# The up part of a feed-forward kernel splits its weights anew in every pass instead of storing the two parts

**Profile.** One profiled execution on the slowest core, in us unless ns is written; L12 is line 12 of the kernel. 1 busy time (PEld: TensorE's weight loads), 2 busy tenths in 40 slices (PEclk: granted clock), 3 DMA queues, 4 the chain that ended last, 5 costly groups with the idle time before them and its releaser, 6 DMA issues. The chain is left out here.

```text
span 2802.1 us, 32181 instructions
## 1 busy us (share of the span) xinstructions
PE 2715.4 (97%) x11640; PEld 2149.4 (77%) x11640; DVE 1543.4 (55%) x2050; ACT 1060.2 (38%) x1605; POOL 156.2 (6%) x206
## 2 busy tenths in 40 slices
PE   8988999997999999999998999999999999999999
PEld 3336887886888887888887788887888888888887
DVE  6978787764455534455533433335546546546444
ACT  4656455553244432234432211112333333333332
POOL 5200010000010000000100000000000000000000
PEclk9999999999999999999999999999999999999999
DMA  8675999999788879788879999999757657657654
GB/s 345 233 300 181 328 330 333 335 314 340 283 302 307 304 266 326 285 310 302 297 266 302 354 356 352 345 354 340 271 210 247 245 209 247 246 206 249 249 201 167
DMA packets 353981, 801.18 MB, mean 286 GB/s; under 512 B 25504, under 2 KB 138144, under 8 KB 348704
## 3 DMA queue, kind: packets, MB, share of 16 engines
q1 hardware_dynamic: 335920, 726.76, 73.2%
q0 software_dynamic: 17088, 59.78, 6.3%
q10 hardware_dynamic: 816, 12.58, 1.1%
HBM read 556.54 MB, written 242.48 MB: 285 GB/s over the span
## 5 line engine op out<-in xcount | busy, mean ns | idle before, releaser
L1650 PE MATMUL ps<-x_hi_P,w_slot 128*128 128x512 f32 x1812 | 711.7, 393 | 35.4 <-ACT p L822 17.5
L1651 PE MATMUL ps<-x_lo_P,w_slot 128*128 128x512 f32 x1812 | 709.5, 392 | 0.0
L1652 PE MATMUL ps<-x_hi_P,w_slot 128*128 128x512 f32 x1812 | 709.0, 391 | 0.0
L1713 PE MATMUL ps<-hh,w_hi 128*128 128x512 f32 x1232 | 480.5, 390 | 7.7 <-DVEq L1364 6.6
L1714 PE MATMUL ps<-hl,w_hi 128*128 128x512 f32 x1232 | 480.1, 390 | 0.0
L1715 PE MATMUL ps<-hh,w_lo 128*128 128x512 f32 x1232 | 480.0, 390 | 0.0
L1650 PEld LDWEIGHTS ps<-x_hi_P,w_slot 128*128 128x128 f32 x1812 | 343.0, 189 | 111.3 <-ACT p L822 18.8
L1652 PEld LDWEIGHTS ps<-x_hi_P,w_slot 128*128 128x128 f32 x1812 | 342.7, 189 | 72.0
L1651 PEld LDWEIGHTS ps<-x_lo_P,w_slot 128*128 128x128 f32 x1812 | 343.2, 189 | 70.7
L1406 DVE TENSOR_TENSOR w_lo<-w_raw,w_hi 128x1408 fp32r<-128x1408 f32 x112 | 181.7, 1622 | 211.4 <-ACT w_hi L897 211.3
L1713 PEld LDWEIGHTS ps<-hh,w_hi 128*128 128x128 f32 x1232 | 231.8, 188 | 56.6 <-issue 7.0
(11 more groups left out here) (187 smaller groups left out, 2641.5 us busy)
## 6 DMA issues: line engine op xcount, KB each, us to landing
w_slot<-whl_dram SPq DMA_DIRECT2D x453, 512.0 KB, 6.0
hl_raw<-h_dram SPq DMA_DIRECT2D x84, 768.0 KB, 7.3
w_raw<-wds_dram SPq DMA_DIRECT2D x64, 704.0 KB, 4.5
h_dram<-hb SPq DMA_DIRECT2D x33, 1280.0 KB, 9.4
whl_dram<-w_hi SPq DMA_DIRECT2D x151, 256.0 KB, 3.4
whl_dram<-w_lo_P SPq DMA_DIRECT2D x151, 256.0 KB, 4.0
w_raw<-wdn SPq DMA_DIRECT2D x48, 704.0 KB, 4.8
w_raw_P<-wgu SPq DMA_DIRECT2D x105, 256.0 KB, 4.1
```

The lines of the kernel that those rows point to most:

```text
L1650: mm(bank, hi[:, w], x_hi[name][:, k, :], start=fresh and k == 0, stop=False, skip_group_check=not fresh)
L1651: mm(bank, hi[:, w], x_lo[name][:, k, :], start=False, stop=False, skip_group_check=not fresh)
L1652: ins = mm(bank, lo[:, w], x_hi[name][:, k, :], start=False, stop=k == KH - 1, skip_group_check=not fresh)
L1713: mm(bank, hi[:, w], hh[stage % 2][:, j, :], start=fresh and j == 0, stop=False, skip_group_check=not fresh)
```

**Old kernel.**

- time, median of 3 runs: 2805.54 us (2802.84 to 2812.71)
- the profiled execution's own time, and its span: 2803.95 us, 2802.1 us
- mean granted TensorE clock: 0.989
- PE (TensorE matmul) busy: 2715.4 us, 97%
- DVE (VectorE) busy: 1543.4 us, 55%
- ACT (ScalarE) busy: 1060.2 us, 38%
- POOL (GpSimd) busy: 156.2 us, 6%
- bytes moved: 801.18 MB, mean 286 GB/s
- matmuls that read `w_slot` (passes 1 to 3): 3 x 1812, from 668.8 to 1949.2 us
- matmuls that read `w_hi` or `w_lo` in the up part (pass 0): 3 x 604, from 231.7 us
- loads `w_slot<-whl_dram`: 453 of 512 KB, median 6.0 us from issue to landing
- stores `whl_dram<-w_hi` and `whl_dram<-w_lo_P`: 151 each of 256 KB, median 3.4 and 4.0 us

**Task.**

```python
def _L0_ffn_ref(x, W_gate, W_up, W_down):  # x: 4096 tokens x 1024
    up = jnp.einsum('td,fd->tf', xf, W_up)       # W_gate, W_up: 2752 x 1024
    gate = jax.nn.silu(jnp.einsum('td,fd->tf', xf, W_gate))
    h = gate * up
    y = jnp.einsum('tf,df->td', h, W_down)       # W_down: 1024 x 2752
    return y.reshape(out_shape)
...
mod = (_silu(L0_c) @ L0_wmod).reshape(L0_c.shape[0], 6, 1, -1)
...
h = _layernorm(x, axis=-1) * (1 + ca) + sa
x = x + ga * _L0_attn_ref(h)                     # softmax over the 2 batch entries
h = _layernorm(x, axis=-1) * (1 + cb) + sb
x = x + gb * _L0_ffn_ref(h, L0_ffn_W_gate, L0_ffn_W_up, L0_ffn_W_down)
```

**Modification.** The high and low parts are stored nowhere any more, and the slot ring is gone. In pass 0 the sums (S1 to S4, not the raw blocks) are stored once, as raw float32, to `wsum_dram`. In passes 1 to 3 each product loads one 256 KB block, a raw one from the input or a raw sum from `wsum_dram`, as soon as the last product that used its place is done; then ACT casts it to the high part and VectorE subtracts to get the low part, as in pass 0 (`w_hi_cast` and `w_lo_part` for all products of the four passes). In pass 0 the low part of a sum, which overwrites it, waits for the sum's store. The last tile (`mixed`) has its own blocks and is reloaded in each pass. Matmuls are the same in number and shape.

```diff
--- before.py
+++ after.py
@@ -76,7 +76,6 @@
                ("P7", 0), ("P7", 1), ("P3", 0), ("P4", 0), ("P4", 1), ("P3", 1)]
 LAST_ORDER = [("P1", 0), ("P1", 1), ("P5", 0), ("P5", 1), ("P6", 0), ("P2", 0), ("P7", 0), ("P2", 1), ("P3", 1),
               ("P4", 0), ("P3", 0)]
-MIXED = ("P1", "P2", "P5", "P3")
 
 
 def order_of(g):
@@ -89,9 +88,10 @@
 POS = {entry: m for m, entry in enumerate(SEQ)}
 M_ALL = len(SEQ)
 M_S = M_ALL // NS
-M_LAST = M_S - len(LAST_ORDER)
 HI_RING = 5
-SLOTS = 9
+W_BLOCK = {"P1": 0, "P2": 1, "P7": 2, "P5": 3, "P4": 3}
+W_SUMS = ("P5", "P6", "P7", "P3")
+MIXED_BLOCK = {"P1": 0, "P2": 1, "P5": 0, "P3": 1}
 AHEAD = 3
 HI_AHEAD = 4
 EARLY = 5
@@ -198,7 +198,6 @@
     w_raw = {pu: sb(f"w_raw_{pu[0]}_{pu[1]}", [KH * P], F32, w_at[pu]) for pu in PAIR_ORDER}
     w_lo = {pu: sb(f"w_lo_{pu[0]}_{pu[1]}", [KH * P], F32R, w_at[pu]) for pu in PAIR_ORDER}
     w_hi = [sb(f"w_hi{r}", [KH * P], F32R, (170 + 2 * r) * K) for r in range(HI_RING)]
-    w_slot = [sb(f"w_slot{r}", [2, KH * P], F32R, (142 + 4 * r) * K) for r in range(SLOTS)]
     p1 = [sb(f"p1_{u}", [T], F32, 2 * K * u) for u in range(2)]
     vv = [sb(f"vv_{u}", [T], F32, 4 * K + 2 * K * u) for u in range(2)]
     ww = sb("ww", [2, T], F32, 8 * K)
@@ -247,7 +246,7 @@
     x2_first = dram("x2_first", [2, P, KD * T])
     x2_dram = dram("x2_dram", [NCH, NGRP, P, KD * GCOLS])
     xr_dram = dram("xr_dram", [NS, 7, NGRP, P, KH * GCOLS])
-    whl_dram = dram("whl_dram", [NTILE, 7, P, 2, KH * P])
+    wsum_dram = dram("wsum_dram", [NTILE, len(W_SUMS), P, KH * P])
     h_dram = dram("h_dram", [NS, 7, P, NPT, T])
     wds_dram = dram("wds_dram", [4, NQ, P, NPT, P])
 
@@ -276,10 +275,9 @@
 
     xp_loaded = {n: sem(f"xp_loaded_{n}") for n in PRODUCTS}
     xhi_ready, x_ready = sem("xhi_ready"), sem("x_ready")
-    w_loaded = {pu: sem(f"w_loaded_{pu[0]}_{pu[1]}") for pu in PAIR_ORDER if pu[0] not in ("P6", "P3") or pu == ("P3", 1)}
-    w_stored = [sem(f"w_stored{r}") for r in range(HI_RING)]
+    w_loaded = {pu: sem(f"w_loaded_{pu[0]}_{pu[1]}") for pu in PAIR_ORDER}
+    w_kept = {pu: sem(f"w_kept_{pu[0]}_{pu[1]}") for pu in PAIR_ORDER if pu[0] in W_SUMS}
     w_sums, whi_ready, w_ready = sem("w_sums"), sem("whi_ready"), sem("w_ready")
-    slot_loaded = [sem(f"slot_loaded{r}") for r in range(SLOTS)]
     prod_done = sem("prod_done")
     n_silu, n_done = sem("n_silu"), sem("n_done")
     p1_copied, v_copied, w_copied = sem("p1_copied"), sem("v_copied"), sem("w_copied")
@@ -319,15 +317,19 @@
 
         return x_count(s, name)
 
-    def held_by_slot(k):
-
-        pairs = len(PAIR_ORDER) // 2
-        if k < pairs:
-            return [max(POS.get((g, u, name), 0) for g in (NPT - 2, NPT - 1)) for name, u in PAIR_ORDER[2 * k:2 * k + 2]]
-        held = [2 * (k - pairs) + i for i in range(2)]
-        return [m for m in range(M_S - HI_RING, M_S) if m % HI_RING in held]
-
-    last_of_slot = {k: max(max(held_by_slot(k)) - M_LAST, 0) for k in range(SLOTS)}
+    def loaded_for(g, u):
+
+        if g < NPT:
+            return tuple(MIXED_BLOCK) if mixed(g, u) else tuple(W_BLOCK)
+        return tuple(name for name, u_ in order_of(g) if u_ == u)
+
+    def loads_count(g, u, name):
+
+        return sum(name in loaded_for(i, u) for i in range(g + 1))
+
+    def last_use(g, u, name):
+
+        return max(POS[(i, u, name)] for i in (g - 2, g - 1) if (i, u, name) in POS)
 
     def sums_count(g, u, which):
 
@@ -378,43 +380,33 @@
             for w in range(WM_RING, NPART - 1):
                 load_part(w)
 
-            def w_source(t, block_of):
-
-                return wgu[t, block_of] if t < NTILE - 1 else wgn[block_of]
-
-            W_BLOCK = {"P1": 0, "P2": 1, "P7": 2, "P5": 3, "P4": 3}
-            MIXED_BLOCK = {"P1": 0, "P2": 1, "P5": 0, "P3": 1}
-
-            def load_w(t, pu):
-
-                sp.dma_start(w_raw[pu][:], w_source(t, (W_BLOCK if t < NTILE - 1 else MIXED_BLOCK)[pu[0]])).then_inc(w_loaded[pu], 16)
+            def load_w(g, u, name):
+
+                t = 2 * (g % NPT) + u
+                if mixed(g, u):
+                    src = wgn[MIXED_BLOCK[name]]
+                elif g >= NPT and name in W_SUMS:
+                    sp.wait_ge(w_kept[(name, u)], 16 * (g % NPT + 1))
+                    src = wsum_dram[t, W_SUMS.index(name)]
+                else:
+                    src = wgu[t, W_BLOCK[name]]
+                sp.dma_start(w_raw[(name, u)][:], src).then_inc(w_loaded[(name, u)], 16)
+
+            def keep_sums(g, u, names):
+
+                for name in names:
+                    sp.wait_ge(w_sums, sums_count(g, u, 1 if name == "P3" else 0))
+                    sp.dma_start(wsum_dram[2 * g + u, W_SUMS.index(name)], w_raw[(name, u)][:]).then_inc(w_kept[(name, u)], 16)
 
             sp.wait_ge(mod_done, FIRST[3])
             for name in ("P5", "P7", "P1", "P2", "P4"):
                 for u in range(2):
-                    load_w(u, (name, u))
+                    load_w(0, u, name)
             for h in range(2):
                 sp.wait_ge(x2f_ready, KD * (h + 1))
                 sp.dma_start(x2_first[h], x_f[:, h].rearrange("p k b c -> p (k b c)")).then_inc(x2f_stored, 16)
                 if h == 0:
                     sp.dma_start(wm_late[3][:], wmod[NPART - 1]).then_inc(wm_last_loaded, 16)
-
-            def store_w(m):
-
-                g, u, name = SEQ[m]
-                i, t = PRODUCTS.index(name), 2 * g + u
-                sp.wait_ge(w_ready, m + 1)
-                sp.dma_start(whl_dram[t, i, :, 0], w_hi[m % HI_RING][:].bitcast(F32)).then_inc(w_stored[m % HI_RING], 16)
-                sp.dma_start(whl_dram[t, i, :, 1], w_lo[(name, u)][:].bitcast(F32)).then_inc(w_stored[m % HI_RING], 16)
-
-            def load_slot(m):
-
-                g, u, name = SEQ[m]
-                j, i, t = m - M_S, PRODUCTS.index(name), 2 * (g % NPT) + u
-                was = POS[(g % NPT, u, name)]
-                sp.wait_ge(w_stored[was % HI_RING], 32 * (was // HI_RING + 1))
-                sp.dma_start(w_slot[j % SLOTS][:].bitcast(F32), whl_dram[t, i]).then_inc(
-                    slot_loaded[j % SLOTS], 16)
 
             def store_h(g):
 
@@ -438,27 +430,31 @@
                 src = {"P1": wdn[0], "P2": wdn[1], "P4": wdn[3], "P6": wds_dram[0], "P3": wds_dram[1], "P7": wds_dram[2], "P5": wds_dram[3]}[name]
                 sp.dma_start(w2_raw[b % 4][:], src[q].rearrange("p j d -> p (j d)")).then_inc(w2_loaded[b % 4], 16)
 
-            for m in range(EARLY):
-                store_w(m)
+            for u in range(2):
+                keep_sums(0, u, W_SUMS[:3])
+            for u in range(2):
+                keep_sums(0, u, W_SUMS[3:])
             for m in range(M_ALL):
                 g, u, name = SEQ[m]
                 s, p, i = g // NPT, g % NPT, STEP[m]
-                if s == 0 and p < NPT - 1 and name in (MIXED if mixed(g + 1, u) else W_BLOCK):
-                    sp.wait_ge(prod_done, m + 1)
-                    sp.wait_ge(w_stored[m % HI_RING], 32 * (m // HI_RING + 1))
-                    load_w(2 * (g + 1) + u, (name, u))
-                if EARLY <= m + AHEAD < M_S:
-                    store_w(m + AHEAD)
-                if s == 0 and p == NPT - 1:
-                    for k in range(SLOTS):
-                        if last_of_slot[k] == i:
-                            sp.wait_ge(prod_done, m + 1)
-                            for last in held_by_slot(k):
-                                sp.wait_ge(w_stored[last % HI_RING], 32 * (last // HI_RING + 1))
-                            load_slot(M_S + k)
-                if m >= M_S and m + SLOTS < M_ALL:
-                    sp.wait_ge(prod_done, m + 1)
-                    load_slot(m + SLOTS)
+                if g + 1 < NS * NPT:
+                    if mixed(g, 1) and i == 0:
+                        for name_ in ("P6", "P7", "P4"):
+                            sp.wait_ge(prod_done, last_use(g + 1, 1, name_) + 1)
+                            load_w(g + 1, 1, name_)
+                    if name in loaded_for(g + 1, u):
+                        sp.wait_ge(prod_done, m + 1)
+                        load_w(g + 1, u, name)
+                if s == 0 and p < NPT - 1:
+                    if i == 10:
+                        keep_sums(g + 1, 0, W_SUMS[:3])
+                    if i == 12 and not mixed(g + 1, 1):
+                        keep_sums(g + 1, 1, W_SUMS[:3])
+                if s == 0 and p:
+                    if i == 0:
+                        keep_sums(g, 0, W_SUMS[3:])
+                    if i == 1 and not mixed(g, 1):
+                        keep_sums(g, 1, W_SUMS[3:])
                 if i == 3 and g > 0:
                     store_h(g - 1)
                 if s < NS - 1:
@@ -735,15 +731,12 @@
             def w_hi_cast(m):
 
                 g, u, name = SEQ[m]
-                if mixed(g, u):
-                    act.wait_ge(w_loaded[(name, u)], 16 if name == "P3" else 16 * (g + 1))
-                elif name in ("P6", "P3", "P5", "P7"):
```

(32 more changed lines are left out.)

**Estimate beforehand.** TensorE was taken to set the pace in the up part, with some 50 us lost at three pass boundaries waiting for data. 2805.5 - 37 (boundaries) + 17 (splits) = 2785 us, range 2764 to 2814 us.

**Outcome.** Change in run time: -1.1%.

The changed kernel takes 2773.55 us (median of 4 runs, 2773.0 to 2775.68) against 2804.19 us for the kernel before (4 runs): ratio 0.9894, 95% interval 0.988 to 0.9907, so 30.6 us or 1.1% faster.

A forecast was written before the change was run, and what follows sets the result against it.

The forecast's parts named there:

- TensorE sets the pace, and the three boundaries hold about 50 us that can be won: Up part, boundaries to passes 1 to 3: TensorE is full elsewhere; missing matmuls there, some 50 us, are all the change can win.
- Fewer bytes give back three quarters of that, 37 us: Pass boundaries: with fewer stores and halved loads, x blocks land earlier, returning about 37 of the 50 us.
- The splits cost 17 us: Passes 1 to 3: added ACT casts and VectorE subtractions cost 7 to 9 us each in passes 1 and 2, 1 us in pass 3.
- the loaded stretch 400 to 500 us of pass 0 lost 25 matmuls because of VectorE's load: Pass 0, VectorE at nearly 80%: 25 matmuls, 5.6 us, lost there, taken as a guide to the splits' cost in passes 1 and 2.
- Pass 0 gains nothing: Pass 0: the sum has no gain there; the new, shorter sums stores should cost nothing.
- The strongest way to slower: Boundaries: ACT waits for x blocks with weight casts queued; they keep 50 us, each pass loses 9 more, about 2825 us; slower 0.18.
- Its other half: Boundaries, in the slower case of about 2825 us: VectorE has x and weight subtractions together.

**Why the forecast held in sum, and where its terms were off.**

The change made the kernel 30.6 us faster, 2773.6 us, where 2785 us (20.5 us faster) had been forecast, in a range of 2764 to 2814 us. **The main cause is bytes.** Storing neither part and loading half as much per product took 176 MB off the DMA queues. The x blocks of the next pass then land sooner at the boundaries (ACT waited 29.3 us for them between 640 and 720 us before, 13.0 us after), and pass 0 loses fewer matmuls. Both directions were run. The kernel before with its slot loads halved, and the same transfers, waits and matmuls in number and order, took 18.0 us less; that part is bytes and nothing else. With its stores left out for all but the first 14 products it took 15.9 us less; there bytes and waits for stores go together. With both cuts, its ring unchanged and nothing split in passes 1 to 3, it fell from 2802.3 to 2765.3 us. The changed kernel, with a useless copy of the same 256 KB behind each load of passes 1 to 3, rose from 2773.6 to 2803.7 us.

How the bytes delay the x blocks can be read from SyncE, which issues all these loads in one order. The time of one x load from issue to landing does not follow the gain (median 9.3 us before, 9.5 with the stores mostly left out, 8.2 in the changed kernel, and 8.2 with the useless copies, too). What changes is how fast SyncE gets its issues out, with the weight loads in between. The table has, for the three boundaries, the time from the first to the sixth issue of the seven x loads, and the matmuls missing there.

| kernel | first to sixth x load, us | missing matmuls |
|---|---|---|
| before | 38.7, 30.1, 30.1 | 88, 55, 84 |
| before, stores mostly left out | 30.7, 30.1, 31.3 | 50, 52, 87 |
| before, slot loads halved | 33.8, 25.8, 26.1 | 73, 20, 53 |
| before, both | 27.8, 25.7, 26.1 | 33, 20, 42 |
| changed | 28.5, 25.6, 25.7 | 54, 39, 47 |
| changed, with useless copies | 37.9, 33.0, 30.0 | 89, 73, 79 |

ACT's total wait for x blocks is a poorer sign, since it depends on when ACT arrives: at the boundary to pass 3 it was 15.6 us before and 16.0 us with halved slot loads, though 31 matmuls came back.

Point by point:

- *TensorE sets the pace, and the three boundaries hold about 50 us that can be won.* Right. The missing matmuls (88, 55 and 84 at 0.225 us) are 51 us before; after it 54, 39 and 47 are missing, 31.5 us.
- *Fewer bytes give back three quarters of that, 37 us.* Right in mechanism, too large in size. With the bytes gone and no split added it was 132 matmuls, 29.7 us; in the changed kernel, with the split, 87 matmuls, 19.6 us. The share of three quarters was a guess that no row priced; 58% came back. Even with fewest bytes and no split ACT still waits 15.8 us for x blocks at each boundary, and each of the seven must still be cast and subtracted, 1.91 and 2.29 us; which of these holds the rest is not shown. Stores and loads shared the first boundary: stores mostly left out gave 38 matmuls there, halved loads 15. At the boundaries to passes 2 and 3 the halved loads gave 35 and 31, and the stores 3 more and 3 fewer.
- *The splits cost 17 us, nearly all of it spread over passes 1 and 2, since VectorE comes to nearly 80% as in pass 0.* Wrong place, and too large a size. From 720 to 1050 us 1465 matmuls are done against 1463 before, with VectorE at 234 instead of 161 us of 330, which is 71%. Adding only casts and subtractions to the kernel with fewer bytes cost 10.3 us (8.9 by the ratios to the kernel before), most of it at the boundaries, where the traces miss 46 matmuls, 10.4 us, and none of it between them. At the boundaries VectorE has the x subtractions too; the subtractions made 8.1 us of it, the casts 2.3 us, which the runs do not tell from none.
- The step behind that error: *the loaded stretch 400 to 500 us of pass 0 lost 25 matmuls because of VectorE's load.* It has the same VectorE work after (74 against 71 us) and lost only 4. A single stretch proves little, though: with the slot loads of the later passes halved, and pass 0 as before, it lost 7. The longer part from 300 to 640 us decides. It had 1466 matmuls before, 1462 with halved slot loads, 1494 with the stores mostly left out and 1493 in the changed kernel. So it was the stores, by their bytes or by the waits for them; these two were not separated. A price was taken from one stretch of one execution, in which two suspects acted at once.
- *Pass 0 gains nothing.* Wrong: it gained 44 matmuls, 9.9 us, for the reason just given. About 6 of the 9.9 us is shown by the kernel before with the stores of all but the first 14 products left out; the rest, 17 matmuls, falls before 300 us, where that kernel still stored, and its cause is not shown.
- *The strongest way to slower: ACT, in order, waits for x blocks with the weight casts behind it, 2825 us.* The pattern exists but is small: TensorE's longest waits at the three boundaries of the changed kernel end at ACT's copy of P1 (4.6, 4.3 and 5.8 us), behind the x casts, against 8.3, 3.7 and 5.5 us before. Its other half, VectorE with x and weight subtractions together, is in the 8.1 us above.

In the forecast's own terms: the 37 us of the boundaries were 29.7, the 17 us of the splits about 10 (together 19.6 us gained at the boundaries), pass 0 gave 9.9 instead of 0, and about 1 us came at the start of the down part. The first two errors are about 7 us each and cancel, which is luck; what is left of the miss is pass 0.

The Trainium skill, *Perfetto Trace Analysis*, section Identifying the Most-Contended Engine, warns that matmul busy share is not a good measure of how close TensorE is to its peak, since matmuls are pipelined. The trace agrees that the share misleads: in the 100 us from 1500 us of the changed kernel TensorE is busy 93% and does 397 matmuls, 89% of the 444 of a full stretch. The granted clock was 0.97 there, so the lower clock level held for a part of it. That is why everything here is counted in matmuls.

**What to carry to other kernels.**

When TensorE is full nearly everywhere, look for the few stretches where its matmul count drops, and ask what they wait for. Here the recomputed split was free between those stretches, with VectorE busy 71% of the time, and was paid only inside them. Price added work from a stretch in which nothing else is short, and from more than one trace: a stretch that has both a busy VectorE and full DMA queues can blame the wrong one. For a load that comes late, look at when it was issued and not only at how long it took from issue to landing. To settle a bandwidth theory run it both ways, halve the bytes in the old kernel with the number of transfers kept, and spend them again in the new one.

**What the runs showed of the hardware.**

- Transfers that nobody waits for still cost time: a copy of 256 KB behind each of 453 loads cost 30.1 us. The DMA shares at the three boundaries were then 0.85, 0.88 and 1.04, at 279, 295 and 347 GB/s. Between the boundaries, from 720 to 1050 us, the same copies cost nothing: 1464 matmuls against 1465, at a share of 0.83.
- The Trainium skill, *HBM Reference*, section Specifications (TRN2), gives about 358 GB/s as the effective bandwidth per core. Of the stretches of 100 us cut at whole hundreds none here is above it (the highest, 358 GB/s, is that from 1600 to 1700 us in the kernel before with most of its stores left out), but the same kernel reached 388 GB/s from 1540 to 1560 us, and the kernel before 421 GB/s from 20 to 40 us. The same section says that a core streaming alone measures well above its share, which these short stretches agree with.
- A DMA issue can itself be slow. At the boundary to pass 3 of the kernel before, SyncE's issues of weight loads took from 0.32 us to 6.83 us each, and the x loads behind them in its order came that much later.
- A stall is followed by a slow stretch. Before, TensorE did 47 matmuls between 660 and 680 us at a granted clock of 0.83, busy 13.8 of 20 us, where a full stretch does 90. By busy time alone 31% is missing, by matmuls 48%: the lower of the two clock levels (1.2 against 2.4 GHz) held for part of the stretch.
